# Eight LayerNorm applications of a token group, from VectorE to ScalarE, in a gated cross-attention and mixture-of-experts block

**Profiler page.** The page is one execution under the profiler, slowest core; times in us unless marked ns, Lnnn a source line. Parts: engine busy times, 40 slices in busy tenths (PEclk is TensorE's granted clock), DMA queues, the critical chain, the costliest instruction groups (busy, mean ns, idle before and its releaser), DMA issues. The chain is left out here.

```text
span 2968.9 us, 47653 instructions
## 1 busy us (share of the span) xinstructions
PE 2868.9 (97%) x14553; PEld 2416.3 (81%) x14553; DVE 1850.8 (62%) x3546; ACT 1548.0 (52%) x4091; POOL 1339.4 (45%) x1268
## 2 busy tenths in 40 slices
PE   7899999999999999999984999999999999999998
PEld 6788888888888888888873888888888888888886
DVE  5567676776677766777754475554647465565733
ACT  4555555555555555555533555555555555555553
POOL 2433333333333333333324746565574756556552
PEclk9999999999999999999996999999999999999999
DMA  7211021111211111111102333333333334233322
GB/s 274 60 58 57 26 76 61 42 57 33 68 61 42 57 58 47 57 42 57 43 29 79 114 107 121 106 110 102 121 113 107 124 109 127 89 123 99 121 75 71
DMA packets 166129, 246.58 MB, mean 83 GB/s; under 512 B 37241, under 2 KB 82529, under 8 KB 165911
## 3 DMA queue, kind: packets, MB, share of 16 engines
q1 hardware_dynamic: 148631, 197.09, 20.9%
q0 software_dynamic: 17408, 48.48, 5.4%
HBM read 186.69 MB, written 60.75 MB: 83 GB/s over the span
## 5 line engine op out<-in xcount | busy, mean ns | idle before, releaser
L1212 POOL TENSOR_TENSOR probs<-exp_scores,inv_sums 128x512 f32<-128x512 f32 (+1 forms) x512 | 349.6, 705 | 820.0 <-PE psum L665 462.5
L32 PE MATMUL psum<-wh,hT 128*128 128x512 f32 x3072 | 714.9, 390 | 0.0
L32 PEld LDWEIGHTS psum<-wh,hT 128*128 128x128 f32 x3072 | 574.5, 188 | 118.9
L32 PE MATMUL psum<-xb,wa 128*128 128x512 f32 x2688 | 625.7, 391 | 16.6 <-POOL xb L1852 9.9
L32 PEld LDWEIGHTS psum<-xb,wa 128*128 128x128 f32 x2688 | 504.5, 188 | 127.7 <-ACT p_copy L1549 11.6
L859 ACT ACTIVATE exp_scores<-psum,neg_max 128x154 f32<-128x154 f32 x1024 | 384.2, 392 | 77.3 <-DVE neg_max L966 75.0
L32 PE MATMUL psum<-wo,attnT 128*128 128x512 f32 x1536 | 414.3, 405 | 1.7 <-DVE attnT L948 1.4
L32 PE MATMUL psum<-xT,wq 128*128 128x512 f32 x1536 | 382.5, 397 | 7.2 <-PEq L105 5.8
L32 PEld LDWEIGHTS psum<-xT,wq 128*128 128x128 f32 x1536 | 288.1, 189 | 76.0 <-issue 6.0
L32 PEld LDWEIGHTS psum<-wo,attnT 128*128 128x128 f32 x1536 | 271.1, 189 | 47.9 <-DVE attnT L948 1.8
L32 PE MATMUL psum<-probsT,values 128*128 128x512 f32 x1152 | 280.8, 397 | 0.3 <-DVE xT L948 0.2
(11 more groups left out here) (186 smaller groups left out, 4088.8 us busy)
## 6 DMA issues: line engine op xcount, KB each, us to landing
w_raw<-in_L_ffn_w_dram SPq DMA_DIRECT2D x256, 256.0 KB, 2.8
x_in<-in_L_ffn_w_dram SPq DMA_DIRECT2D x64, 512.0 KB, 4.3
x_in<-in_x_dram SPq DMA_DIRECT2D x16, 1024.0 KB, 5.1
partial<-in_x_dram SPq DMA_DIRECT2D x64, 256.0 KB, 2.7
x_dram<-x SPq DMA_DIRECT2D x16, 1024.0 KB, 5.1
out_dram<-x SPq DMA_DIRECT2D x16, 1024.0 KB, 7.1
keys_dram<-stage SPq DMA_DIRECT2D x4, 1232.0 KB, 7.1
keys<-keys_dram SPq DMA_DIRECT2D x32, 154.0 KB, 3.1
```

What stands on the lines that cost most here:

```text
L32: ins = pe.matmul(out, stationary(s), moving(m), start=first and n == 0, stop=last and n == len(PASSES) - 1, skip_group_check=added)
L1212: ins = pool.tensor_tensor(probs[:, cols].rearrange("p (h n) -> p h n", n=wide)[:, :, 0:n], exp_scores[:, u % 2, :, first:first + n], inv_ ...
```

**Starting point.**

- time, median of 3 runs: 2972.83 us (2967.12 to 2975.3)
- profiled execution, time: 2970.58 us
- profiled execution, span: 2968.9 us
- PE busy: 2868.9 us, 97%
- PEld busy: 2416.3 us, 81%
- DVE busy: 1850.8 us, 62%
- ACT busy: 1548.0 us, 52%
- POOL busy: 1339.4 us, 45%
- granted TensorE clock, mean: 0.988

**Reference program.**

```python
# x (4, 2048, 512), ctx (4, 154, 384), 16 heads of 64, 8 experts; all float32
def layernorm(x):  # eps 1e-5, no affine part
    return (x - mean(x)) / sqrt(var(x) + eps)

x = x + tanh(g_xattn[0]) * cross_attention(layernorm(x), ctx, Wq, Wk, Wv, Wo, bo)
x = x + tanh(g_ffn[0])   * top1_moe(layernorm(x), router_w, w1, w2)   # capacity 1024 per expert
```

**Change tried.**

`normalise` moves from DVE's stream into ACT's, in the same units. The DVE form was one instruction, `(x - mean) * rstd`, with two scalars per partition. The ACT form is one activation, `Identity(rstd * x + shift)`, with `shift = -mean * rstd`. For `shift`, DVE makes `-mean` beside the statistics and POOL multiplies it by `rstd` after the power, behind a semaphore of its own. DVE's add of the last projection, which overwrites `x1`, waits for the second norm to have read it.

```diff
@@ attention_block, tensors and semaphores
+    neg_mean = sb(stack, "neg_mean1", [P, 2, TILES], F32)
+    shift = sb(stack, "shift1", [P, 2, TILES], F32)
+    root_taken = sem("root_taken1")
@@ ScalarE
+        def normalise(which, g, t):
+            act.wait_ge((norm1_rstd, norm2_rstd)[which], g + which)
+            if which == 1 and t >= 2 and not (isinstance(g, int) and g == NG - 1):
+                act.wait_ge(norm2T_ready, TILES * g + t - 1)
+            dst, src = ((x_in[:, t, :], x_in[:, t, :]), (norm2_places(g, t)[0], x1[:, t, :]))[which]
+            act.activation(dst, src, ACT.Identity, bias=shift[:, which, t:t + 1],
+                           scale=rstd[:, which, t:t + 1]).then_inc((norm1_done, norm2_done)[which], 1)
@@ ScalarE, t == 0, after probs_hi(g, u)
+                    if prev and u == 4:
+                        for s in range(2 if cur else TILES):
+                            normalise(1, g - 1, s)
@@ ScalarE, t == 1, after exp(g2, u2)
+                    if prev and cur and u == 5:
+                        normalise(1, g - 1, 2)
+                    if nxt and u == 9:
+                        for s in range(TILES):
+                            normalise(0, g + 1, s)
@@ ScalarE, t == 3, last
+                    if prev and cur and u == 7:
+                        normalise(1, g - 1, 3)
@@ VectorE, add_projection
             if last and t == 0 and not (isinstance(g, int) and g == 0):
                 dve.wait_ge(x1_stored, 32 * g)
+                dve.wait_ge(norm2_done, TILES * g)
@@ VectorE
-        def normalise(which, g, t):
-            dve.wait_ge((norm1_rstd, norm2_rstd)[which], g + which)
-            if which == 1 and t >= 2 and not (isinstance(g, int) and g == NG - 1):
-                dve.wait_ge(norm2T_ready, TILES * g + t - 1)
-            dst, src = ((x_in[:, t, :], x_in[:, t, :]), (norm2_places(g, t)[0], x1[:, t, :]))[which]
-            dve.tensor_scalar(dst, src, mean_var[:, which, t, 0:1], rstd[:, which, t:t + 1],
-                              ALU.subtract, ALU.mult).then_inc((norm1_done, norm2_done)[which], 1)
@@ VectorE, norm_stats
+                dve.tensor_scalar(neg_mean[:, which, :], mean_var[:, which, :, 0], -1.0, None, ALU.mult)
                 dve.tensor_scalar(var_eps[:, which, :], mean_var[:, which, :, 1], EPS, None, ALU.add)\
                    .then_inc((norm1_stats, norm2_stats)[which], 1)
@@ VectorE, units 4, 5, 7 and 9
-                        normalise(1, g - 1, 0)
-                        normalise(1, g - 1, 1)
-                        normalise(1, g - 1, 2)
-                        for s in range(TILES):
-                            normalise(0, g + 1, s)
-                        normalise(1, g - 1, 3)
@@ GpSimd, root
-            pool.tensor_tensor(rstd[:, which, :], var_eps[:, which, :], half_neg[:, :], ALU.pow)\
+            pool.tensor_tensor(rstd[:, which, :], var_eps[:, which, :], half_neg[:, :], ALU.pow).then_inc(root_taken, 1)
+            pool.wait_ge(root_taken, 2 * g - 1 if which == 0 else 2 * NG - 1 if isinstance(g, int) and g == NG - 1 else 2 * g + 2)
+            pool.tensor_tensor(shift[:, which, :], neg_mean[:, which, :], rstd[:, which, :], ALU.mult)\
                 .then_inc((norm1_rstd, norm2_rstd)[which], 1)
```

More of the change, by code:

```diff
@@ L1072, in group @@
                         invert(g2, u2)
-                    if prev and u == 4:
-                        normalise(1, g - 1, 0)
-                        normalise(1, g - 1, 1)
                     if nxt and u == 8:
@@ L1092, in group @@
                         tile_stats(1, 0)
-                    if prev and u == 5:
-                        normalise(1, g - 1, 2)
                     if nxt and u == 5:
@@ L1097, in group @@
                         tile_stats(0, 1)
-                    if nxt and u == 9:
-                        for s in range(TILES):
-                            normalise(0, g + 1, s)
                     if prev and u == 13:
@@ L1135, in group @@
                         add_projection(g1, q1, 3)
-                    if prev and u == 7:
-                        normalise(1, g - 1, 3)
                     if u == 11 and nxt:
```

**Forecast.** The prediction took PE to bound the attention, with DVE's time off the path. Minus 2, plus 4 for the groups, plus 1 for the drain: about 3 us more than 2972.8, so 2975 us, range 2968 to 2984.

**Outcome.** The kernel needs nearly the same time, 0.49% more.

The changed kernel takes 2986.03 us (2984.49 to 2988.53, 6 runs); the kernel before took 2973.55 us in the same series. The medians differ by 12.5 us; the ratio taken over the runs is 1.0049, 95% interval 1.0039 to 1.0059, that is 11.6 to 17.5 us: slower. The profiled execution of the changed kernel took 2985.72 us with a span of 2984.0 us; DVE's busy time fell from 1850.8 to 1792.5 us and ACT's rose from 1548.0 to 1630.4 us.

The account below looks back on a forecast made before the run.

Parts of the forecast that it names:

- PE as the pace: In the attention PE sets the pace: busy 1299.64 of 1300 us at full clock, DVE 918 and ACT 701.
- DVE's relief: In the attention, the DVE time taken away, eight applications of about 0.55 us a group, is off the path.
- the one place where the change could cost: Unit 9: four tiles on ACT delay the last second-norm transpose's copy, which PE's probability transposes need; stall 0.3 us a group.
- the size of one activation: Unit 9 on ACT: activations of 512 columns start 0.49 us apart, so the four tiles take 1.96 us.
- The slack of 1.8 us: Unit 9: the copy of the last second-norm transpose ends at 683.35, PE needs it at 685.13.
- the term for the groups: Attention, unit 9: a stall of PE of 0.3 us in each of 14 groups, 4 us in all.
- strongest way to a slower end: Unit 9: four activations don't overlap, 0.6 us or more each; 14 stalls and the drain give about 2985 us; slower 0.18.
- The 2 us that PE was to get back: Attention steady state: PE's 13 waits of 0.18 us for DVE's application, 2.3 us in all, go; minus 2 us.
- The drain: After the last group: negated mean, extra product on POOL and ACT's first tile add about 1 us to PE's wait.

**Why the prediction was wrong.**

**The main cause.** The change cost 12.5 us by the medians because the four first-norm tiles stand in ACT's stream ahead of the copy of a transposed second-norm tile, and PE, which had stood idle for only 0.4 of 1300 us, waits for that copy before its next transposes of the probabilities. The wait shows as 0.68 us of idle PE in each of 14 groups; the transposes start 0.84 us later, and the group takes 92.53 us instead of 91.63, 11.7 us over the 13 full steps of the attention. Two kernels show it, ten runs each: with the four tiles alone put back on DVE the time was 2972.79 us against 2972.02 before, and with all eight tiles left on ACT, but one of the four moved to an earlier place and two behind the copy, it was 2972.21 us.

**What held.** The prediction took PE as the pace and DVE's relief as worth next to nothing; so it was, 58 us less of DVE's busy time bought nothing. It also found the one place where the change could cost, and followed it through the shared bank: ACT's four tiles, the copy behind them, the transposes that wait.

**The step that failed: the size of one activation.** The prediction let the four tiles start 0.49 us apart, as plain copies of 512 columns do on ACT, so that the copy would end 0.2 us after PE needs it; it rounded up to 0.3 us for the scale and bias, 4 us in all. The tiles started 0.70 us apart ((2.94 - 0.83) / 3). Before the change PE loaded for these transposes 2.66 us after its query matmuls had begun (685.13 - 682.47); with the change the copy ends 3.59 us after they begin (691.01 - 687.42), 0.93 us too late instead of 0.2. The slack of 1.8 us was read rightly; what was to go into it was 2.8 us (four steps of 0.70) and had been put at 1.96. With the stall at 0.90 us a group in place of 0.3, the term for the groups is 11.7 us and not 4.

**Why one is longer.** With the scale and the bias both from memory an activation of 128x512 took 0.83 us, with either alone 0.73 to 0.74, with none 0.64; dropping four of the eight such operands in the four tiles cut PE's wait from 9.5 to 4.5 us. The section "What ACT_TABLE_LOAD costs" of the page "ScalarE: Activation LUTs" of the Trainium skill gives 186 ns + 0.833 ns per column with immediates, and about 93 ns for each [128,1] pointer operand. By an estimate from these figures the form of the change is 0.80 us and the plain one 0.61, and the trace agrees within 0.03 us. The page's overlap of 93 ns between neighbours gives, as an estimate, a start every 0.71 us, where the trace has 0.70.

**The slower end was named, with another reason.** The prediction's strongest way to a slower end was 2985 us, by activations that don't overlap and take 0.6 us or more each, for a stall of 0.7 us or more. They do overlap (0.83 long, 0.70 apart), but they are longer, and the groups lost 0.90 us each. That the time came out near 2985 us is thus right in the size of the stall and not in its reason; a slower time had been given a chance of 0.18.

**The small terms.** The 2 us that PE was to get back came to nothing: its weight loads had waited 2.3 us in all, 0.18 each, for the second norm, and these waits went, but the transposes themselves start 2.79 us after the query matmuls in both kernels (654.78 - 651.99 and 659.75 - 656.96), because those matmuls were still running. With the second norm alone on ACT the group took 91.65 to 91.70 us, no less than the 91.63 to 91.67 before. The drain, where the second norm of the last group runs with no group beside it, was put at 1 us: the first transpose there came 0.5 us later. So 11.7 + 0.5 = 12.2 us are accounted for; the medians differ by 12.5 us, with an interval of 11.6 to 17.5.

**What stays open.** The two profiled executions differ by more, 15.1 us (2985.72 - 2970.58), and the rest lies in the drain: 43.45 us in the changed kernel, 40.15 before, 3.3 us more, the 0.5 us among them. TensorE stood at its lower level, 1.2 GHz (granted clock 0.50), through all the router matmuls there: 3.42 us for the first 16, against 1.85 before, at a granted clock of 1.00. ACT's longer chain does not bring this by itself: three kernels that normalise in the drain on ACT as well took 39.94 to 40.64 us there. Nor do the stalls of the groups: with the same stalls and only the drain back on DVE it was 40.80 us, and 1.85 us for those matmuls. The changed kernel was traced in one execution, so whether its other runs lost these 3 us too is not shown, and their times don't tell: they lie between 2984.49 and 2988.53 us, and those of the kernel before between 2966.28 and 2975.3.

**What to carry to other kernels.**

Work taken from one engine with much idle time to another is judged by what stands behind it in the new stream, not by busy shares: find the next instruction there that the pace-setting engine waits for, and hold its slack against the whole batch put ahead of it. Price the moved instruction by its own form; on ACT a plain copy is no measure for an activation with scale and bias from memory. If the batch doesn't fit, split it around that instruction: here one of the four tiles in an earlier place and two behind the copy made the move free (2972.21 us against 2972.02), though it gained nothing either.

**What the runs showed of the hardware.**

An operand per partition from memory costs an activation of 128x512 0.10 us each, whether scale or bias (0.64, 0.73, 0.74, 0.83 us), and neighbours with both start 0.70 us apart, where plain copies out of PSUM start 0.49 us apart. The four tiles that DVE normalised in 1.89 us take ACT 2.94 us. The clock in the drain, where PE has paused for 5 us, comes back at different moments from one traced kernel to another, with the same instructions in the drain: the first 16 router matmuls took 1.85, 1.85, 1.98 and 3.42 us in four kernels, at a mean granted clock of 1.00, 1.00, 0.93 and 0.50. So 2 or 3 us there in a single profile are by themselves no evidence on a change.
